# A mixture-of-experts block on one core: expert tiles in pairs, results stored by SyncE, router weights made on VectorE

## The chip, the cores and the metric

The program runs on one core of one Trainium2 chip. The metric is the device time of one execution in microseconds (us), shown as the median of three runs. The engines of a core are TensorE (PE, matrix products; PEld is its weight load), VectorE (DVE), ScalarE (ACT), GpSimd (POOL) and SyncE (SP), which only issues DMAs. Each has its own in-order queue of instructions, and they meet only at semaphores. A core has 16 DMA engines, which all its queues share.

## The reference

For 16 batches of 256 tokens of width 128 it computes, in float32:

```
x = x + 0.5 * ffn(layernorm(x))      # 64 experts, the best 8 per token
x = x + attention(layernorm(x))      # 16 heads of 64, exact softmax
x = x + 0.5 * ffn(layernorm(x))
ffn: probs = softmax(x @ gate_w.T); top 8, divided by their sum
     out = sum over experts e of  w_e * ((silu(x @ wg_e) * (x @ wu_e)) @ wd_e)
```

The gate and up products have 96 columns each for an expert, the down product has 128.

## The kernel before

**Three blocks** follow each other: `first_feed_forward`, `attention`, `experts` (the second feed-forward). At the end of each all engines meet.

**Routing.** For each batch a `Router` normalises 256 rows (`stats`, `rstd`, `norm`), forms 64 logits per token, picks the best 8 with DVE's max, and counts tokens per expert with small matmuls. Every (token, expert) pair gets a slot in a table in HBM that has a region for each expert. `place` (L188) writes the rows there: 16 indirect DMAs per batch, issued by POOL, each with 128 rows. A row holds the normalised token, its 64 unnormalised weights (`weigh`, L172, on POOL) and the inverse of their sum (L165, on DVE). `Lists` then turns the counts into tables: for each tile of 128 rows its first row in HBM, its expert's weight offset, its column.

**The expert pipeline** (`Expert`) handles one tile of 128 rows per step. In step c, PE does `turn_x(c+3)` (L335, transpose), `gate_up(c+2)` (L349), `turn_h(c+1)` (L369) and `down(c)` (L382), in that order. ACT does `take_xT(c+3)` (L341), `silu(c+2)` (L356), `take_hT(c+1)` (L375). DVE does `h(c+2)` (L362, silu times up) and `weighted(c)` (L390, which multiplies the product by weight and inverse). The rows come in by a DMA that SP issues (`load`, L324) into one of 12 slots; it waits for `weighted(c-12)`. PE, SP, DVE and ACT fetch table values into registers for 8 tiles at a time (L313).

**First feed-forward.** The batches form two halves. SP first issues the zero fills of all tables and the load of the expert weights. Batches 0 to 7 are routed, then 192 tiles of the first half run while batches 9 to 15 are routed between them, then 192 tiles of the second half. ACT stores the results (`store`, L329) at a row that the lists computed. During the second half POOL fetches the results of the first 8 batches back (L1103, 16 indirect DMAs a batch) and DVE adds them up (`fold_rows`, L543).

**Attention.** 16 batches, each in 8 steps t of two heads. PE, ACT and DVE work on scores, softmax and context. Beside it POOL fetches the results of batches 8 to 15 (L669, by `GATHER_AT`), `fold` adds them at the start of the batch named in `FOLD_AT`, and the second router runs one batch behind: DVE does `norm` at t = 2, `pick` at t = 4 and `slots` at t = 5, POOL `weigh`, `router.rstd` and 16 `place` DMAs. DVE's `slots` waits in L163 for POOL's `weigh`.

**Experts.** 320 tiles through the same pipeline. POOL writes each result tile with one indirect DMA (L1249) to the tokens' rows, and at the end SP loads them back and DVE and PE sum them.

Of the kernel before, what the change touches and what calls it, by code (L numbers as in the profile page):

```python
# [13 lines left out]
P = 128  # L14
D = 128
# [11 lines left out]
HALF = BATCH // 2  # L27
HALF_REGION = HALF * SEQ
REGION = TOKENS
SHORT_ROW, ROW = 196, 212  # L30
W_COL, INV_COL, KEY_COL, DEST_COL = D, D + E, D + E + 1, D + E + 1 + TOP_K
PICKED = -3.0e38
GU, EW = 2 * F, 2 * F + D
HALF_TILES = 192
SLOT_TILES = 320
DUMMY = SLOT_TILES * P
XG, YS, IDX_GROUP, IDX_SLOTS = 12, 8, 4, 4
REGS = 8
STORE_BEHIND = 2
BATCH_TILES = HALF_TILES // HALF  # L40


class Router:


    def __init__(self, nc, sem, tag, ps, shared, index, slot_of, long_rows):
# [9 lines left out]
        self.counted, self.weighed, self.summed = s("counted"), s("weighed"), s("summed")  # L56
        self.index_ready, self.row_ready, self.dest_ready = s("index_ready"), s("row_ready"), s("dest_ready")
        self.placed = [s(f"placed{n}_") for n in range(2)]

    CHAIN = 5  # L60
    SENT = 2 * TOP_K * 16

    def stats(self, dve, r):
        nc = self.nc
        for s in range(2):
            last = nc.vector.bn_stats(self.stats_s[:, s, :], self.xs[:, 2 * r + s, :])
        last.then_inc(self.moments, 1)
        dve.wait_ge(self.moments, 2 * r + 1)
        for s in range(2):
            last = nc.vector.bn_aggr(self.mean_var[:, s, :], self.stats_s[:, s, :])  # L70
        last.then_inc(self.moments, 1)
        dve.wait_ge(self.moments, 2 * r + 2)
        nc.vector.tensor_scalar(self.var_eps[:, :], self.mean_var[:, :, 1], LN_EPS, None, ALU.add).then_inc(self.var_ready, 1)

    def rstd(self, pool, r):
        pool.wait_ge(self.var_ready, r + 1)
        self.nc.gpsimd.tensor_tensor(self.rstd_s[:, :], self.var_eps[:, :], self.neg_half[:, 0:2], ALU.pow).then_inc(self.rstd_ready, 1)

    def norm(self, dve, r):
        dve.wait_ge(self.rstd_ready, r + 1)  # L80
        if r >= 2:
            dve.wait_ge(self.placed[r % 2], self.SENT * (r // 2))
        for s in range(2):
            last = self.nc.vector.tensor_scalar(self.xr[:, r % 2, s, 0:D], self.xs[:, 2 * r + s, :], self.mean_var[:, s, 0:1],
                                                self.rstd_s[:, s:s + 1], ALU.subtract, ALU.mult)
        last.then_inc(self.xn_ready, 1)

    def turn(self, pe, r):
        pe.wait_ge(self.xn_ready, r + 1)
        if r >= 1:  # L90
            pe.wait_ge(self.counted, r)
        for s in range(2):
            last = self.nc.tensor.transpose(self.ps[:, s * P:(s + 1) * P], self.xr[:, r % 2, s, 0:D], self.ident[:, :])
        last.then_inc(self.turned, 1)
# [18 lines left out]
    def pick(self, dve, r):  # L113
# [11 lines left out]
        if r >= 1:  # L125
            dve.wait_ge(self.weighed, r)
# [20 lines left out]
    def slots(self, dve, r, cnt):  # L147
        nc, ps, par, slot = self.nc, self.ps, r % 2, self.slot_of(r)
# [7 lines left out]
        keys = self.xr[:, par, :, KEY_COL:KEY_COL + TOP_K] if self.long_rows else self.keys  # L156
# [4 lines left out]
        nc.vector.tensor_scalar(self.index[:, r, :, :], keys[:, :, :], -1.0, None, ALU.add).then_inc(self.index_ready, 1)  # L161
        dve.wait_ge(self.weighed, r + 1)
        nc.vector.tensor_reduce(self.sums[:, :], self.xr[:, par, :, W_COL:W_COL + E], AX.X, ALU.add).then_inc(self.summed, 1)  # L163
        dve.wait_ge(self.summed, r + 1)
        nc.vector.reciprocal(self.xr[:, par, :, INV_COL], self.sums[:, :]).then_inc(self.row_ready, 1)  # L165

    def weigh(self, pool, r):
        pool.wait_ge(self.exp_done, r + 1)
        pool.wait_ge(self.mask_ready, r + 1)
        if r >= 2:  # L170
            pool.wait_ge(self.placed[r % 2], self.SENT * (r // 2))
        self.nc.gpsimd.tensor_tensor(self.xr[:, r % 2, :, W_COL:W_COL + E], self.exp_s[:, :, :], self.mask[:, :, :],  # L172
                                     ALU.mult).then_inc(self.weighed, 1)
        if self.long_rows:
            self.nc.gpsimd.tensor_scalar(self.xr[:, r % 2, :, DEST_COL:DEST_COL + TOP_K], self.dest0[:, :, :], float(r * SEQ * TOP_K),
                                         None, ALU.add).then_inc(self.dest_ready, 1)

    def place(self, pool, r, table, between):
        pool.wait_ge(self.index_ready, r + 1)
        pool.wait_ge(self.row_ready, r + 1)  # L180
        if self.long_rows:
            pool.wait_ge(self.dest_ready, r + 1)
        for n in range(2 * TOP_K):
            if n in between:
                between[n]()
            s, k = n // TOP_K, n % TOP_K
            width = ROW if self.long_rows else SHORT_ROW
            self.nc.gpsimd.indirect_dma_start(out=table, out_offset=bass.IndirectOffsetOnAxis(ap=self.index[:, r, s, k:k + 1], axis=0),  # L188
                                              in_=self.xr[:, r % 2, s, 0:width], in_offset=None).then_inc(self.placed[r % 2], 16)


class Lists:


    def __init__(self, nc, sem, tag, ps, scratch, tables, tiles, region, match):
        self.nc, self.ps, self.tiles, self.region, self.match = nc, ps, tiles, region, match
        (self.c, self.cT, self.ci, self.ni, self.n, self.start, self.end, self.expert, self.tile, self.other, self.slot,
         self.hot, self.t_expert, self.t_start, self.t_count, self.nth, self.left, self.first, self.spare, self.strict,
         self.ident) = scratch
        self.base, self.weight, self.column = tables[:3]  # L200
        self.key, self.dummy = tables[3:] if match else (None, None)
        self.to, self.offset = (None, None) if match else tables[3:]
# [20 lines left out]
    def on_dve(self, dve, cnt, cnt0):  # L223
# [10 lines left out]
        nc.vector.tensor_tensor(self.c[:, 0:E], cnt[:, :], cnt0[:, :], ALU.subtract).then_inc(self.given, 1)  # L234
        yield
# [15 lines left out]
        if not self.match:  # L251
            nc.vector.scalar_tensor_tensor(out=self.offset[:, :], in0=ps[:, N:N + E], scalar=float(P), in1=cnt0[:, :], op0=ALU.mult, op1=ALU.subtract)
# [11 lines left out]
        if not self.match:  # L264
            nc.vector.tensor_scalar(a(self.t_count), a(self.left), -1.0, 0.0, ALU.mult, ALU.max)
        step(nc.vector.scalar_tensor_tensor(out=a(self.first), in0=a(self.nth), scalar=float(P), in1=a(self.first), op0=ALU.mult, op1=ALU.add))
        if not self.match:
            step(nc.vector.scalar_tensor_tensor(out=a(self.t_count), in0=a(self.t_start), scalar=float(P), in1=a(self.t_count), op0=ALU.mult, op1=ALU.add))
# [7 lines left out]
        if not self.match:  # L276
            nc.vector.tensor_tensor(self.to[:, :], a(self.first), a(self.t_count), ALU.add)
            nc.vector.tensor_copy(self.base[:, :], a(self.left)).then_inc(self.ready, 1)
            return
# [12 lines left out]
class Expert:  # L292


    def __init__(self, nc, sem, tag, bank, buffers, tables, per_table):
        self.nc, self.tables, self.per_table = nc, tables, per_table
# [4 lines left out]
        self.xg_in = [s(f"xg_in{n}_") for n in range(XG)]  # L301
        self.sent = [s(f"sent{n}_") for n in range(YS)]
# [3 lines left out]
        self.weights, self.columns, self.from_rows, self.to_rows = {}, {}, {}, {}  # L306

    def registers(self, engine, which, c, into, top):

        if c % REGS == 0:  # L310
            table = self.tables[c // self.per_table][which]
            at = c % self.per_table
            values = self.nc.values_load_multi_w_load_instructions(  # L313
                table[0:1, at:at + REGS], engines=(engine,), min_val=0, max_val=top,
# [16 lines left out]
    def turn_x(self, pe, c):  # L331
        pe.wait_ge(self.xg_in[c % XG], 16 * (c // XG + 1))
        if c >= 2:
            pe.wait_ge(self.xT_taken, c - 1)
        self.nc.tensor.transpose(self.xT_ps[c % 2][:, 0:P], self.xg[:, c % XG, 0:D], self.ident[:, :]).then_inc(self.x_turned, 1)  # L335

    def take_xT(self, act, c):
        act.wait_ge(self.x_turned, c + 1)
        if c >= 2:
            act.wait_ge(self.gu_done, c - 1)  # L340
        self.nc.scalar.activation(self.xT[:, c % 2, :], self.xT_ps[c % 2][:, 0:P], ACT.Copy).then_inc(self.xT_taken, 1)  # L341

    def gate_up(self, pe, c):
        at = self.registers(REG.PE, 1, c, self.weights, (E - 1) * EW)
        pe.wait_ge(self.xT_taken, c + 1)
        if c >= 2:
            pe.wait_ge(self.h_ready, c - 1)
# [4 lines left out]
    def silu(self, act, c):  # L352
        act.wait_ge(self.gu_done, c + 1)
        if c >= 2:
            act.wait_ge(self.h_ready, c - 1)
# [1000 lines left out]
```

## Time and profile before

| | us |
|---|---|
| median of three runs | 2043.63 (2042.17 to 2045.03) |
| profiled execution, its own time | 2043.94 |
| its span | 2042.1 |
| first feed-forward: routing until the first load of a tile | 0 to 222.5 |
| first feed-forward: 384 expert tiles | 225.6 to 724 |
| attention | 727 to about 1525 |
| experts: 320 result tiles | 1585.5 to 1990 |

Busy time is a share of the span: PE 73%, DVE 60%, POOL 56%, ACT 51%. No engine is full over the whole; each block has its own limit. A row of a timeline gives start, duration, engine, line and operation, then in brackets how long the engine was idle before and what ended it. Granted clock is TensorE's, where 1.00 is 2.4 GHz.

### The profile page before, as it was taken

Reading aid. Unit: us, or ns where it says so; the run is one execution under the profiler, and the core shown is the slowest. Engines: PE = TensorE matmul, PEld = TensorE weight load, DVE = VectorE, ACT = ScalarE, POOL = GpSimd, SP = SyncE. Lnnn points to the kernel's source line nnn. Section 1 sums busy time; section 2 is a strip of 40 time slices with the busy share of each in tenths; the row PEclk is TensorE's granted clock in tenths of the full one; section 3 lists DMA queues with packets and bytes.
Section 4 is the critical chain, followed back from the end, with each engine's and each line's share of the span. In section 5 each row is a group of like instructions: output and inputs, shape, how many; then the busy total and the mean of one; then the engine's idle time right before and its main releaser. Section 6 shows DMA issues by size and latency. Waiting matters only on the chain. (4 is left out here: it accounts for less than half of the span.)

```text
span 2042.1 us, 42340 instructions
## 1 busy us (share of the span) xinstructions
PE 1491.5 (73%) x9306; PEld 1100.8 (54%) x9306; DVE 1216.5 (60%) x4700; ACT 1043.7 (51%) x3737; POOL 1133.7 (56%) x1228
## 2 busy tenths in 40 slices
PE   0011487888888875988888887699961888888866
PEld 0001366666667653666666665476740666666655
DVE  1113265555666664777777776688752656666654
ACT  0000365554555554666666665577740656555540
POOL 4766454553755206455555555644552777777770
PEclk9999999988999987999999998899985989999988
DMA  9999765665777611111111111111111545445539
GB/s 306 332 340 291 218 189 160 182 166 153 188 182 183 157 59 42 41 46 50 46 46 46 47 49 51 56 35 42 55 50 45 148 134 146 138 141 139 140 103 370
DMA packets 282015, 271.13 MB, mean 133 GB/s; under 512 B 35632, under 2 KB 256944, under 8 KB 279216
## 3 DMA queue, kind: packets, MB, share of 16 engines
q1 hardware_dynamic: 183328, 151.89, 26.7%
q0 software_dynamic: 43008, 91.30, 13.8%
q10 hardware_dynamic: 55440, 25.22, 4.2%
q8 instruction: 92, 1.51, 0.3%
q14 instruction: 147, 1.20, 0.2%
HBM read 121.60 MB, written 146.67 MB: 131 GB/s over the span
## 5 line engine op out<-in xcount | busy, mean ns | idle before, releaser
L1249 POOL DMA_INDIRECT y_rows<-ys,e_index x320 | 307.4, 961 | 125.2 <-issue 60.9
L188 POOL DMA_INDIRECT placed_half<-xr,index x256 | 248.8, 972 | 133.0 <-issue 79.3
L188 POOL DMA_INDIRECT placed_rows<-xr,index x256 | 261.9, 1023 | 90.5 <-issue 72.1
L844 ACT ACTIVATE prob<-bank,neg_max 128x256 f32<-128x256 f32 x512 | 237.5, 473 | 111.6 <-DVE neg_max L935 111.4
L349 PE MATMUL bank<-expert_s,z_e_xT 128*128 x768 | 216.4, 366 | 42.9 <-ACT z_e_xT L341 35.8
L935 DVE TENSOR_REDUCE neg_max<-bank 128x2 f32<-128x512 f32 x256 | 175.2, 685 | 40.4 <-PE bank L739 40.1
L362 DVE SCALAR_TENSOR_TENSOR z_e_h<-bank,z_e_silu 128x96 f32<-128x96 f32 x384 | 98.3, 256 | 159.8 <-ACT z_e_silu L356 153.2
L749 PE MATMUL bank<-ident,prob 128*128 128x128 f32 x1024 | 166.5, 286 | 34.3 <-DVE prob L945 28.7
L390 DVE TENSOR_SCALAR ys<-bank,xg 128x128 f32<-128x128 f32 x320 | 130.9, 409 | 99.5 <-DMA y_rows<-ys,e_index 46.8
L341 ACT ACTIVATE z_e_xT<-bank 128x128 f32<-128x128 f32 x384 | 106.2, 277 | 163.2 <-PE bank L335 96.6
L390 DVE TENSOR_SCALAR z_ys<-bank,z_xg 128x128 f32<-128x128 f32 x384 | 157.1, 409 | 50.6 <-issue 26.6
L349 PE MATMUL bank<-expert_s,e_xT 128*128 x640 | 173.1, 354 | 16.7 <-ACT e_xT L341 16.4
L382 PE MATMUL bank<-expert_s,z_e_hT 96*128 x768 | 180.3, 318 | 0.2
L1103 POOL DMA_INDIRECT rows_of<-y_half,index_y x128 | 123.0, 961 | 97.4 <-issue 37.8
L852 ACT ACTIVATE probT<-bank 128x512 f32<-128x512 f32 x256 | 153.7, 600 | 34.9 <-PE bank L749 20.0
L945 DVE TENSOR_SCALAR prob<-prob,row_inv 128x256 f32<-128x256 f32 x512 | 166.1, 366 | 9.0
L349 PEld LDWEIGHTS bank<-expert_s,z_e_xT 128*128 128x128 f32 x768 | 124.1, 203 | 69.1 <-issue 65.5
L749 PEld LDWEIGHTS bank<-ident,prob 128*128 128x128 f32 x1024 | 112.6, 143 | 86.5 <-DVE prob L945 46.4
L382 PE MATMUL bank<-expert_s,e_hT 96*128 x640 | 149.8, 318 | 0.1
L760 PE MATMUL bank<-probT,v_s 128*64 128x256 f32 x1024 | 148.6, 414 | 0.0
L739 PE MATMUL bank<-qk 64*128 64x256 f32 x1024 | 146.9, 406 | 0.0
L669 POOL DMA_INDIRECT rows_of<-y_half,index_y x128 | 123.3, 963 | 37.6 <-issue 37.2
(227 smaller groups left out, 3404.6 us busy)
## 6 DMA issues: line engine op xcount, KB each, us to landing
z_xg<-placed_half SPq DMA_DIRECT2D x384, 98.0 KB
xg<-placed_rows SPq DMA_DIRECT2D x320, 106.0 KB
y_half<-z_zeros SPq DMA_DIRECT2D x2, 12288.0 KB, 96.6
y_half<-z_ys ACTq DMA_DIRECT2D x384, 64.0 KB
parts<-y_rows SPq DMA_DIRECT2D x16, 1024.0 KB, 28.8
placed_half<-z_zeros SPq DMA_DIRECT2D x2, 6272.0 KB, 44.3
expert_s<-in_expert_w SPq DMA_DIRECT2D x4, 2560.0 KB, 28.0
placed_rows<-z_zeros SPq DMA_DIRECT2D x1, 6784.0 KB, 89.0
```

Source lines behind the costliest of these rows:

```text
L188: self.nc.gpsimd.indirect_dma_start(out=table, out_offset=bass.IndirectOffsetOnAxis(ap=self.index[:, r, s, k:k + 1], axis=0), in_=self.xr[ ...
L349: self.nc.tensor.matmul(self.gu_ps[c % 2][:, 0:GU], self.xT[:, c % 2, :], flat[:, bass.ds(at, GU)], start=True, stop=True).then_inc(self.g ...
L382: self.nc.tensor.matmul(self.y_ps[c % 2][:, 0:D], self.hT[0:F, c % 2, :], flat[:, bass.ds(self.weights[c % (2 * REGS)] + GU, D)], start=Tr ...
L390: self.nc.vector.tensor_scalar(self.ys[:, c % YS, :], self.y_ps[c % 2][:, 0:D], self.xg[:, c % XG, bass.ds(at + W_COL, 1)], self.xg[:, c % ...
L739: last = nc.tensor.matmul(score_ps(2 * p + hh)[:, qt * SEQ:(qt + 1) * SEQ], qk[r, p, 0, qt * P:(qt + 1) * P], qk[r, p, 1, :], start=True, ...
L749: last = nc.tensor.transpose(turn_ps[:, kt * SEQ + qt * P:kt * SEQ + (qt + 1) * P], prob[:, h % PROB_SLOTS, qt, kt * P:(kt + 1) * P], iden ...
L760: last = nc.tensor.matmul(ctx_ps[r:r + DH, 0:SEQ], v_s[:, kt, h * DH:(h + 1) * DH], probT[:, h % 4, kt, :], start=(kt == 0), stop=(kt == 1))
L844: last = nc.scalar.activation(prob[:, h % PROB_SLOTS, qt, :], score_ps(h)[:, qt * SEQ:(qt + 1) * SEQ], ACT.Exp, bias=neg_max[:, h, qt:qt + ...
L852: nc.scalar.activation(probT[:, h % 4, :, :].rearrange("p k q -> p (k q)"), turn_ps[:, :], ACT.Copy).then_inc(probT_ready, 1)
L935: nc.vector.tensor_reduce(neg_max[:, h, :], score_ps(h)[:, :].rearrange("p (t k) -> p t k", k=SEQ), AX.X, ALU.max, negate=True).then_inc(m ...
L945: last = nc.vector.tensor_scalar(prob[:, h % PROB_SLOTS, qt, :], prob[:, h % PROB_SLOTS, qt, :], row_inv[:, h, qt:qt + 1], None, ALU.mult)
L1249: nc.gpsimd.indirect_dma_start(out=y_rows, out_offset=bass.IndirectOffsetOnAxis(ap=e_index[:, c // IDX_GROUP % IDX_SLOTS, c % IDX_GROUP:c ...
```

## The change

Two tiles make a pair: every ACT instruction of the pipeline now covers two tiles, the result copy of DVE too, PE's and DVE's other instructions come twice in a row. The router's weight is multiplied into `h` (the product of silu and up), and the inverse of the sum and the factor 0.5 are multiplied into the weights on DVE when the row is made, so `weigh` on POOL is gone. The results of the first feed-forward are stored at fixed places, one DMA for a pair, by SP. The zero fill of the result tables is gone, and the fill of the second router's table stands between the two groups. `xr` has 4 buffers in place of 2. The first feed-forward folds 6 batches instead of 8, attention 10 instead of 8.

```
-SHORT_ROW, ROW = 196, 212
+SHORT_ROW, ROW = 192, 208
-XG, YS, IDX_GROUP, IDX_SLOTS = 12, 8, 4, 4
+XG, YP, IDX_GROUP, IDX_SLOTS = 12, 4, 4, 4
+XR = 4
-STORE_BEHIND = 2
+STORE_BEHIND = 4
...
+        weight = self.xr[:, at, :, W_COL:W_COL + E]
+        nc.vector.tensor_tensor(weight, self.exp_s[:, :, :], self.mask[:, :, :], ALU.mult).then_inc(self.weighed, 1)
         dve.wait_ge(self.weighed, r + 1)
+        nc.vector.tensor_reduce(self.sums[:, 0:2], weight, AX.X, ALU.add).then_inc(self.chain, 1)
+        nc.vector.tensor_scalar(self.sums[:, 2:4], self.sums[:, 0:2], 2.0, None, ALU.mult).then_inc(self.chain, 1)
+        nc.vector.reciprocal(self.sums[:, 4:6], self.sums[:, 2:4]).then_inc(self.chain, 1)
+        for s in range(2):
+            last = nc.vector.tensor_scalar(weight[:, s, :], weight[:, s, :], self.sums[:, 4 + s:5 + s], None, ALU.mult)
-    def weigh(self, pool, r):
...
-    def load(self, sp, c, table, width):
-        base = self.registers(REG.SP, 0, c, self.from_rows, table.shape[0] - P)
-        if c >= XG:
-            sp.wait_ge(self.y_ready, c - XG + 1)
-        sp.dma_start(self.xg[:, c % XG, 0:width], table[bass.ds(base, P), :]).then_inc(self.xg_in[c % XG], 16)
-    def store(self, act, c, table):
-        base = self.registers(REG.Activation, 3, c, self.to_rows, table.shape[0] - P)
-        act.wait_ge(self.y_ready, c + 1)
-        act.dma_start(table[bass.ds(base, P), :], self.ys[:, c % YS, :]).then_inc(self.sent[c % YS], 16)
+    def load(self, sp, q, table, width):
+        if q >= XG // 2:
+            sp.wait_ge(self.h_ready, q - XG // 2 + 1)
+        for c in (2 * q, 2 * q + 1):
+            base = self.registers(REG.SP, 0, c, self.from_rows, table.shape[0] - P)
+            sp.dma_start(self.xg[:, c % XG, 0:width], table[bass.ds(base, P), :]).then_inc(self.xg_in[q % (XG // 2)], 16)
+    def store(self, sp, q, first, table):
+        sp.wait_ge(self.y_ready, q + 1)
+        rows = slice(2 * P * (q - first), 2 * P * (q - first + 1))
+        sp.dma_start(table[rows, :].rearrange("(t p) d -> p t d", p=P), self.ys[:, q % YP, :, :]).then_inc(self.sent[q % YP], 16)
...
+                for g, pairs in enumerate(PAIRS_OF):
+                    sp.wait_ge(lists[g].ready, 1)
+                    wait_placed(sp, FROM[g + 1])
+                    for q in pairs:
+                        expert.load(sp, q, placed_group[g], SHORT_ROW)
+                        if q - STORE_BEHIND in pairs:
+                            expert.store(sp, q - STORE_BEHIND, pairs.start, y_group[g])
+                    for q in pairs[-STORE_BEHIND:]:
+                        expert.store(sp, q, pairs.start, y_group[g])
+                    if g == 0:
+                        clear(3, placed_rows, ROW, REGION)
...
-            GATHER_AT = [0, 0, 0, 0, 1, 2, 3, 4, 5, 6, 7, 8, 9, 9, 10, 10]
-            FOLD_AT = [GATHER_AT[2 * j + 1] + 1 for j in range(HALF)]
+            LATER = range(FOLDS_BEFORE, BATCH)
+            GATHER_AT = [0, 0, 0, 1, 2, 2, 3, 4, 4, 5, 6, 6, 7, 8, 8, 9, 10, 10, 11, 12]
+            FOLD_AT = [GATHER_AT[2 * n + 1] + 1 for n in range(len(LATER))]
```

SP's queue early in the first group of expert tiles, before. TENSOR_LOAD fetches table values, ISA forms an address, `z_xg` is the buffer of loaded rows.

```order
L313 TENSOR_LOAD z_list_0
L324 ISA
L324 DMA z_xg<-placed_half 128x196
L324 ISA
L324 DMA z_xg<-placed_half 128x196
L324 ISA
L324 DMA z_xg<-placed_half 128x196
```

The same place now; `y_group` is the table of results in HBM, `z_ys` the result buffer.

```order
L334 DMA z_xg<-placed_group 128x192
L342 DMA y_group<-z_ys 128x2x128
L334 ISA
L334 DMA z_xg<-placed_group 128x192
L334 ISA
L334 DMA z_xg<-placed_group 128x192
L342 DMA y_group<-z_ys 128x2x128
L334 ISA
L334 DMA z_xg<-placed_group 128x192
```

A store now stands between every two pairs of loads. It waits for the results of the pair four behind the one just loaded.

POOL's queue in attention, before, from the start of the block to the first batch of `place`. L657 is attention's own `rstd`, L77 the router's, L669 a fetch of results.

```order
L657 TENSOR_TENSOR rstd<-var_eps,neg_half 128x2 x2
L662 TENSOR_TENSOR xs<-xs,bias 128x256
L657 TENSOR_TENSOR rstd<-var_eps,neg_half 128x2
L662 TENSOR_TENSOR xs<-xs,bias 128x256
L669 DMA rows_of<-y_half,index_y 128x128 x32
L77 TENSOR_TENSOR r_rstd<-r_var_eps,neg_half 128x2
L657 TENSOR_TENSOR rstd<-var_eps,neg_half 128x2
L662 TENSOR_TENSOR xs<-xs,bias 128x256
L669 DMA rows_of<-y_half,index_y 128x128 x8
L172 TENSOR_TENSOR xr<-r_exp,r_mask 128x2x64
L175 TENSOR_SCALAR xr<-dest 128x2x8
L188 DMA placed_rows<-xr,index 262144x212 x14
```

The same stretch now, with the lines of the changed file.

```order
L684 TENSOR_TENSOR rstd<-var_eps,neg_half 128x2 x2
L689 TENSOR_TENSOR xs<-xs,bias 128x256
L697 DMA rows_of<-y_group,index_y 128x128 x16
L684 TENSOR_TENSOR rstd<-var_eps,neg_half 128x2
L689 TENSOR_TENSOR xs<-xs,bias 128x256
L697 DMA rows_of<-y_group,index_y 128x128 x8
L84 TENSOR_TENSOR r_rstd<-r_var_eps,neg_half 128x2
L684 TENSOR_TENSOR rstd<-var_eps,neg_half 128x2
L689 TENSOR_TENSOR xs<-xs,bias 128x256
L697 DMA rows_of<-y_group,index_y 128x128 x8
L192 DMA placed_rows<-xr,index 262144x208 x13
```

The 32 fetches at the start are now 16, then 8, with the `rstd` of the third batch between them, and the weights no longer stand ahead of `place`.

## Rows read from the trace of the kernel before

**Rows 1.** Busy time by stretch: PE, PEld, DVE, ACT, POOL, clock, DMA share, GB/s.

```profile
222.00:727.00 505.00, 415.59 (x2390) 322.64 (x2390) 300.95 (x1047) 279.43 (x1195) 249.59 (x264) 0.95 0.64 170
745.00:1334.00 589.00, 487.67 (x3405) 343.13 (x3407) 417.53 (x1401) 366.80 (x1107) 320.78 (x343) 0.93 0.14 45
```

**Rows 2.** Instructions that read the loaded tiles, first group (PE transposes, L335).

```profile
L335 PE MATMUL bank<-ident,z_xg x192: 271/274/476, 225.6 to 487.1; 128*128 128x128 f32 x192
```

**Rows 3.** Timeline of DVE, end of the second group.

```profile
723.21 0.95 DVE L390 TENSOR_SCALAR z_ys<-bank,z_xg 128x128 f32<-128x128 f32 x2 [0.38 <-PE bank L382]
```

**Rows 4.** Timeline of PE in the packed pipeline, four starts of one tile step.

```profile
468.81 0.28 PE L335 MATMUL bank<-ident,z_xg 128*128 128x128 f32 x1
468.93 0.50 PE L349 MATMUL bank<-expert_s,z_e_xT 128*128 x2
469.26 0.27 PE L369 MATMUL bank<-ident,z_e_h 128*96 128x128 f32 x1
...
469.62 0.27 PE L335 MATMUL bank<-ident,z_xg 128*128 128x128 f32 x1
```

**Rows 5.** Timeline of POOL in attention: `rstd`, one per batch of attention.

```profile
768.29 0.70 POOL L657 TENSOR_TENSOR rstd<-var_eps,neg_half 128x2 f32<-128x2 f32 x1 [22.15 <-DVE var_eps L912]
835.23 0.69 POOL L657 TENSOR_TENSOR rstd<-var_eps,neg_half 128x2 f32<-128x2 f32 x1 [15.03 <-DVE var_eps L912]
...
1218.12 0.72 POOL L657 TENSOR_TENSOR rstd<-var_eps,neg_half 128x2 f32<-128x2 f32 x1 [9.85 <-DVE var_eps L912]
...
1334.87 0.73 POOL L657 TENSOR_TENSOR rstd<-var_eps,neg_half 128x2 f32<-128x2 f32 x1 [9.84 <-DVE var_eps L912]
...
1375.75 0.72 POOL L657 TENSOR_TENSOR rstd<-var_eps,neg_half 128x2 f32<-128x2 f32 x1 [10.85 <-DVE var_eps L912]
```

**Rows 6.** Experts: POOL's indirect DMAs, ns min/median/max, first and last start.

```profile
L1249 POOL DMA_INDIRECT y_rows<-ys,e_index x320: 957/962/1007, 1585.5 to 1989.1; - x160
```

**Rows 7.** Groups by line and shape, 230 to 470 us: h and silu.

```profile
L362 DVE SCALAR_TENSOR_TENSOR z_e_h<-bank,z_e_silu 128x96 f32<-128x96 f32 x176 | 45.0, 255 | 73.2 <-ACT z_e_silu L356 70.1 <-PE bank L369 2.1
L356 ACT ACTIVATE z_e_silu<-bank 128x96 f32<-128x96 f32 x176 | 44.0, 250 | 20.9 <-PE bank L349 19.7
```

**Rows 8.** Instructions that write the context copy of attention, ns min/median/max.

```profile
L953 DVE COPY ctxT<-bank x128: 408/424/427, 753.6 to 1511.0; 128x256 f32<-128x256 f32 x128
```

**Rows 9.** Chain of waits where the experts block starts: start, us, what.

```profile
1576.06 0.52 SPq L313
...
1576.77 0.34 SPq L324
...
1577.31 2.05 DMA xg<-placed_rows
```

**Rows 10.** DMA issues: size, median us to landing.

```profile
xs<-in_x SPq DMA_DIRECT2D x1, 128.0 KB, 2.4
```

**Rows 11.** Timeline from the first tile load, SP.

```profile
222.52 38.48 SPq L324 DMA_DIRECT2D z_xg<-placed_half  x34
```

**Rows 12.** Timeline of the start: the second x load lands, fill, POOL.

```profile
1.75 1.92 SPq L1047 DMA_DIRECT2D placed_half<-z_zeros  x1
...
9.90 0.49 DVE L66 BATCH_NORM_STATS2 r_stats<-xs 128x6 f32<-128x128 f32 x2 [4.17 <-DMA xs<-in_x]
...
31.36 1.24 POOL L188 DMA_INDIRECT placed_half<-xr,index  x1 [18.80 <-DMA placed_half<-z_zeros]
```

**Rows 13.** Timeline of POOL, end of routing of the first eight batches.

```profile
194.75 0.97 POOL L188 DMA_INDIRECT placed_half<-xr,index  x1 [6.43 <-issue]
...
213.66 0.96 POOL L188 DMA_INDIRECT placed_half<-xr,index  x1 [0.30 <-issue]
```

**Rows 14.** Waits in three stretches of attention: total us, times, longest.

```profile
DVE rows_of L543 <- DMA rows_of<-y_half,index_y: 17.0, 1, 17.0
...
DVE r_sums L163 <- POOL xr L172: 31.7, 6, 5.3
...
DVE r_sums L163 <- POOL xr L172: 30.7, 2, 15.4
```

More of the change, by code:

```diff
@@ L61, with stats @@
+        self.placed = [s(f"placed{n}_") for n in range(XR)]
+    CHAIN = 8
     SENT = 2 * TOP_K * 16
-    def stats(self, dve, r):
+    def stats(self, dve, first, batches, done):
         nc = self.nc
-        for s in range(2):
[L66 to L85, printed above, removed]
+        rows = slice(2 * first, 2 * (first + batches))
@@ new lines, in stats @@
+        for row in range(rows.start, rows.stop):
+            last = nc.vector.bn_stats(self.stats_s[:, row, :], self.xs[:, row, :])
+        last.then_inc(self.moments, 1)
+        dve.wait_ge(self.moments, 2 * done + 1)
+        for row in range(rows.start, rows.stop):
+            last = nc.vector.bn_aggr(self.mean_var[:, row, :], self.stats_s[:, row, :])
+        last.then_inc(self.moments, 1)
+        dve.wait_ge(self.moments, 2 * done + 2)
+        nc.vector.tensor_scalar(self.var_eps[:, rows], self.mean_var[:, rows, 1], LN_EPS, None, ALU.add).then_inc(self.var_ready, 1)
@@ new lines, in rstd, with norm @@
+    def rstd(self, pool, first, batches, done):
+        rows = slice(2 * first, 2 * (first + batches))
+        pool.wait_ge(self.var_ready, done + 1)
+        self.nc.gpsimd.tensor_tensor(self.rstd_s[:, rows], self.var_eps[:, rows], self.neg_half[:, rows], ALU.pow).then_inc(self.rstd_ready, 1)
+    def norm(self, dve, r, made):
+        dve.wait_ge(self.rstd_ready, made)
+        if r >= XR:
+            dve.wait_ge(self.placed[r % XR], self.SENT * (r // XR))
+        for s in range(2):
+            row = 2 * r + s
+            last = self.nc.vector.tensor_scalar(self.xr[:, r % XR, s, 0:D], self.xs[:, row, :], self.mean_var[:, row, 0:1],
+                                                self.rstd_s[:, row:row + 1], ALU.subtract, ALU.mult)
@@ L178, in place @@
[L178 to L185, printed above, removed]
+        if self.long_rows:
+            nc.vector.tensor_scalar(self.xr[:, at, :, DEST_COL:DEST_COL + TOP_K], self.dest0[:, :, :], float(r * SEQ * TOP_K), None, ALU.add)
+        dve.wait_ge(self.exp_done, r + 1)
@@ new lines, in slots, with place @@
+        nc.vector.reciprocal(self.sums[:, 4:6], self.sums[:, 2:4]).then_inc(self.chain, 1)
+        dve.wait_ge(self.chain, r * self.CHAIN + 8)
+        for s in range(2):
+            last = nc.vector.tensor_scalar(weight[:, s, :], weight[:, s, :], self.sums[:, 4 + s:5 + s], None, ALU.mult)
+        last.then_inc(self.row_ready, 1)
+    def place(self, pool, r, table, first, stop):
+        if first == 0:
+            pool.wait_ge(self.index_ready, r + 1)
+            pool.wait_ge(self.row_ready, r + 1)
+        for n in range(first, stop):
@@ L331, in turn_x @@
[L331 to L341, printed above, removed]
@@ new lines, in down @@
+    def down(self, pe, q):
+        pe.wait_ge(self.hT_taken, q + 1)
+        if q >= 2:
+            pe.wait_ge(self.y_ready, q - 1)
+        flat = self.expert_s[0:F, :, :].rearrange("p e f -> p (e f)")
+        for n in range(2):
+            at = self.weights[(2 * q + n) % (2 * REGS)]
+            last = self.nc.tensor.matmul(self.y_ps[q % 2][:, n * D:(n + 1) * D], self.hT[0:F, q % 2, n * P:(n + 1) * P],
+                                         flat[:, bass.ds(at + GU, D)], start=True, stop=True)
+        last.then_inc(self.y_done, 1)
@@ L677, in _ @@
                 for b in range(BATCH):
-                    if b == 1:
-                        router.rstd(pool, 0)
+                    halves = [t for t in range(len(GATHER_AT)) if GATHER_AT[t] == b]
+                    for t in halves[:-1]:
+                        gather(t)
                     if b + 2 < BATCH:
@@ new lines, in first_feed_forward, with group_of, routed @@
+            FOLD_EVERY = 13
+            LIST_ROOM = 12
+            def group_of(r):
+                return next(g for g in range(len(GROUPS)) if r < FROM[g + 1])
+            def routed(g):
+                first, stop = (BEFORE if g == 0 else FROM[g + 1]), (FROM[g + 2] if g < LAST else FROM[g + 1])
+                count = max(stop - first, 1)
+                each = (len(PAIRS_OF[g]) - LIST_ROOM) // count
+                return {PAIR_FROM[g] + each * n: first + n for n in range(stop - first)}
@@ L1257, in _ @@
                 pe.wait_ge(lists.ready, 1)
-                for c in range(-3, SLOT_TILES):
-                    expert.on_pe(pe, c, TILES_OF)
+                for q in range(-3, PAIRS_HERE.stop):
+                    expert.on_pe(pe, q, PAIRS_HERE)
                 for b in range(1, BATCH, 2):
```

594 lines of the change are left out of this document (298 added, 296 removed).

## The prediction

> **What bounds the kernel now.** I read the page first, then busy time by stretch, the timelines, the waits and the chain, because no engine is full over the whole and each block has its own limit. The expert tiles of the first feed-forward fill 505 us; there PE is busy for 82%, ACT for 55% and the DMA engines for 64% [rows 1]. 192 tiles take 261.5 us in the first group [rows 2], and all 384 take from 225.6 to 724.2, 498.6 us, or 2.60 us for two tiles [rows 2, 3]. One step of PE, packed and at full clock, is 0.81 us (468.81 to 469.62), so 1.62 us for two [rows 4]: an averaged 1 us of each two tiles is waiting, register fetches and routing. Before the first tile POOL sets the pace with 128 indirect DMAs. In attention a batch takes 40.9 us when nothing disturbs it, 47.9 us while POOL also fetches results, and 58.4 us twice [rows 5]. In the experts block POOL's 320 DMAs stand 1.265 us apart (403.6 us for 319 distances) without a hole [rows 6].
>
> **The expert pairs: the term that decides.** What is gone: ACT issues no stores and needs three instructions for two tiles. But in this stretch ACT has slack already. What is new stands in SP's queue. Before, the load of tile c waited for tile c-12, 9 steps ahead of its use. Now the load of pair q stands behind the store of pair q-5, which waits for the result copy of pair q-5. PE uses pair q in its step q-3, the step that also makes the result of q-3. So there is a loop: result of q-5, store, two loads, transpose of q, result of q-3. It spans two steps, and two periods T cannot be shorter than it.
>
> From the transpose of pair q to the result copy of q-3: two transposes 0.24, the first gate-up 0.33, the second 0.50 to its end, so 1.07 [rows 4]. Then silu on 192 columns: 0.25 for 96 [rows 7], and a column costs about 1.06 ns, since 255 and 424 ns are 96 and 256 columns on DVE [rows 7, 8], so 0.35 and 0.03 to start. DVE's queue has h(q-1) ahead of the copy: 2 x 0.255 [rows 7] and 0.04 to start; then the copy of 256 columns, 0.42 [rows 8]. The sum is 2.42, less a little overlap: 2.40 us.
>
> From there to the next transpose: the store's issue 0.34, a wait and an address 0.26, the first load's issue to the second's 0.54, and the landing after that [rows 9]. The landing is 2.05 us in a quiet moment [rows 9]; a 128 KB load took 2.4 [rows 10]; the first tile load, issued at 222.52 and used at 225.6, took 3.1 [rows 2, 11]. I take 2.5, near the middle row, since the DMA share here stays near two thirds. That makes 3.64, and 2T = 6.04, T = 3.02. Every fourth pair SP fetches registers, 0.52 [rows 9], and PE does too (I take the same); both stand in the loop: 1.04 / 4 = 0.26 if all of it shows. T = 3.25 rounded down a little. Lower end: landing 2.05 and the fetches hidden, 2T = 5.59, T = 2.79. Upper end: landing 3.1 and the fetches in full, T = 3.57, and 0.05 for a lower clock after gaps, 3.62.
>
> The Trainium skill ("DMA: Bandwidth & Descriptors", section "Anatomy of one DMA") gives a fixed cost of about 2.0 us plus bytes over 436 GB/s, so an estimate of 2.2 us for a load; the quiet row agrees within 0.2. By it T would be 3.13 and the whole 23 us shorter than below; it says nothing against the loop, since the fixed part is what the loop pays.
>
> 192 pairs at 3.25 are 624 us. Seven batches routed between them, the second lists and six folds cost most of the 27 us by which the first group of 192 tiles was slower than the second (261.5 against about 234, from three steps after its last transpose at 487.0 to 724.2 [rows 2, 3]); much of it now falls into waits. I take 22. 646 - 498.6 = **+147**. The last fold, which stood behind the last copy, is now far ahead of the end: **-3**.
>
> **Between the groups.** The fill of the second router's table now stands in SP's queue between the last store of one group and the first load of the next. The fill at the start ran from 9.9, when the x load ahead of it on the same queue had landed, to 31.4 [rows 12]: 21.5 us for 8192 rows of 784 bytes. With 832 bytes it is 22.8, and 1.9 us to issue [rows 12], 0.3 for the store, 3 until the first pair lands. PE, DVE and ACT have nothing to do in it, since all pairs are done. About 28, and a pipeline of pairs fills and drains a little longer: **+29** (24 to 34). The waits on lists and on `place` are over by then.
>
> **The start.** The fill of the first table no longer stands behind the large x load: 31.4 becomes about 24.5. POOL from 31.4 to 214.6 is 128 x 1.26 = 161.3, one stop of 6.4 beside the lists, and 15.6 for `rstd` and `weigh` between the DMAs [rows 12, 13]. The last part shrinks to 2. Then 8 us passed until the first load [rows 11], in which the last rows landed under the traffic of the fills; the largest fills go or move, so I take 3.5, an estimate between the 2.4 of a small load [rows 10] and half of 8. The first load is at 198 in place of 222.5: **-24** (-18 to -28).
>
> **Attention.** DVE waited in L163 for POOL's `weigh`: 5.3 us in each batch with fetches and 15.4 twice; and once 17.0 for 32 fetches that POOL could start only after the `rstd` at 768.3 [rows 5, 14]. The product is now DVE's own, and 16 fetches stand ahead of that `rstd`. A batch with a fold is then 47.9 - 5.3 = 42.6, which 58.4 - 15.4 = 43.0 confirms. DVE gets five more small operations, at most 0.255 each [rows 7], 1.3 us, of which I let 0.8 show. POOL has up to 32 DMAs in a batch, 40.5 us of its 43.5, alternating with 24, so its `rstd` comes in time. From 768.3 to 1334.9 there are 11 batches, 566.6 us [rows 5]. Now 8 with a fold at 43.5 and 3 without at 41.7: 473. **-93** (-105 to -70, the latter if POOL comes late with half of its `rstd`).
>
> **Experts.** POOL's DMAs stay, 1.265 apart; two tiles give it 2.53 us, PE needs 1.62, and no store stands in SP's queue. A result slot pair comes free when POOL has six more tiles to write, 7.6 us, longer than any landing above. Only the first result comes later: **+4**.
>
> Sum: 2042.1 + 147 - 3 + 29 - 24 - 93 + 4 = 2102. The execution lies 1.8 above its span and 0.3 above the median, so **2104 us**.
>
> **Rivals.**
> 1. *The loop is short enough, and the kernel gets faster.* Without the pairs the sum is -87, so it decides at 192 T + 22 - 498.6 = 87, T = 2.94. With T = 2.79, the lower end, pairs cost +59 and the time is 2016. For it: the quiet landing of 2.05, and that fetches can lie under waits. Against it: the DMA share of 0.64. Chance 0.18.
> 2. *The loop does not exist*, SP runs ahead and pairs go at PE's pace with routing, about 2.1: 1880. Only if the queue order were not kept. 0.02.
> 3. *Landing is slow*, since store and loads share one queue: T = 3.62, 2175. For it: the 3.1 us. 0.12.
> 4. *POOL comes late in attention*, because 32 DMAs fill a batch: 46 us more there, 2150. Against: the 24 in between. 0.05.
> 5. *DVE's new operations stop POOL.* POOL stood for 6.43 us while DVE made the lists [rows 13]; if each of the five new operations stopped it for its duration, the first eight batches would grow by 10: 2114. 0.08. [...]
>
> **How the numbers follow.** The forecast with T from 2.95 to 3.45 has 0.55 and its own range is 2047 to 2142. The range for 8 in 10 reaches to rival 1 and rival 3: **2015 to 2180**. A change under 0.2%, 4 us, can't be told from none. Faster 0.20 (rivals 1 and 2), same 0.03 (the edge of the forecast), slower 0.77.
>
> **What would show it.** In the profile after: results of a pair 3.25 us apart; PE idle ahead of the transposes with the load's DMA as releaser, about 1.4 us a pair; SP waiting for the result copy. A hole of 25 to 30 us with only DMA traffic between the groups. The first tile load near 198. No wait of DVE for POOL in attention, batches of 41 to 44 us. POOL's DMAs in the experts block 1.265 apart. Wrong would be: PE waiting for ACT or DVE and not for loads, or batches of attention still near 48.

## The result, and the profile after

| kernel | median us | range | runs |
|---|---|---|---|
| before | 2043.4 | 2042.2 to 2045.0 | 4 |
| changed | 2099.6 | 2097.9 to 2101.3 | 4 |

The ratio is 1.0275, 95% interval 1.0257 to 1.0292: the change costs 56 us. Within one execution of each kernel (spans 2042.1 and 2097.0) the difference splits at three events: the issue of the first tile load, the end of the last result copy of the first feed-forward, and the first result DMA of the experts block.

| stretch | before | after | difference | forecast |
|---|---|---|---|---|
| start to first load | 222.5 | 192.1 | -30 | -24 |
| expert tiles, with what lies between the groups | 501.6 | 681.0 | +179 | +147 - 3 + 29 = +173 |
| attention, to the first result DMA of the experts | 861.3 | 764.4 | -97 | -93 |
| experts and the end | 456.6 | 459.5 | +3 | +4 |

The events of before are in [rows 3, 6, 11]. The changed kernel's are in the lists of instructions by line (ns shortest/median/longest, then first and last start in us):

```profile
L418 DVE COPY z_ys<-bank x192: 411/415/425, 203.3 to 872.7; 128x256 f32<-128x256 f32 x192
...
L334 SPq DMA_DIRECT2D z_xg<-placed_group x384: 332/333/17248, 192.1 to 865.5; - x192
...
L1296 POOL DMA_INDIRECT y_rows<-ys,e_index x320: 965/969/997, 1637.5 to 2043.7; - x160
```

Busy time by stretch (PE, PEld, DVE, ACT, POOL, granted clock, DMA share, GB/s) for the first group, the gap, the second group:

```profile
194.70:530.00 335.30, 221.40 (x1236) 193.60 (x1237) 129.81 (x518) 123.85 (x331) 119.17 (x124) 0.86 0.45 130
530.00:560.00 30.00, 0.73 (x6) 0.57 (x5) 3.59 (x13) 0.00 (x0) 17.82 (x19) 0.55 0.94 300
560.00:873.00 313.00, 201.28 (x1152) 173.02 (x1151) 113.10 (x368) 96.46 (x288) 73.06 (x78) 0.90 0.42 115
```

Against [rows 1] everything in the tile stretches is emptier: PE is busy for 66% and 64% (82% before) and the DMA engines for 0.45 and 0.42 (0.64). When all shares fall, the time goes into waiting on one another. The groups of the page and the waits of SP's queue say on what:

```profile
L349 PE MATMUL bank<-ident,z_xg 128*128 128x128 f32 x384 | 94.5, 333 | 294.2 <-DMA z_xg<-placed_group 262.7
```

```profile
SPq L342 <- DVE z_ys L418: 343.9, 178, 7.8
```

The 262.7 us hold one wait that is not the loop's, the 59.3 us ahead of the very first pair, as the waits from 194 to 530 show (total, times, longest):

```profile
PE bank L349 <- DMA z_xg<-placed_group: 161.3, 67, 59.3
```

So PE waits some 203 us for rows between pairs, 1.06 a pair, and SP, which has to fetch them, waits 343.9 us for results. That is the loop, seen from two engines. One turn of it, from the timeline (start, duration):

```profile
716.09 0.44 PE L349 MATMUL bank<-ident,z_xg 128*128 128x128 f32 x2
...
718.32 0.41 DVE L418 COPY z_ys<-bank 128x256 f32<-128x256 f32 x1
...
720.61 0.69 PE L349 MATMUL bank<-ident,z_xg 128*128 128x128 f32 x2 [2.60 <-DMA z_xg<-placed_group]
...
721.09 1.49 PE L365 MATMUL bank<-expert_s,z_e_xT 128*128 x4
...
723.65 0.54 PE L349 MATMUL bank<-ident,z_xg 128*128 128x128 f32 x2
...
723.90 0.42 DVE L418 COPY z_ys<-bank 128x256 f32<-128x256 f32 x1 [0.27 <-PE bank L410]
...
724.35 0.38 SPq L342 DMA_DIRECT2D y_group<-z_ys  x1
...
724.92 0.87 SPq L334 DMA_DIRECT2D z_xg<-placed_group  x2
...
727.53 0.44 PE L349 MATMUL bank<-ident,z_xg 128*128 128x128 f32 x2 [2.02 <-DMA z_xg<-placed_group]
```

Follow it from 720.61: transposes; result copy ends at 724.32 (3.71 later); store at 724.35; two loads to 725.79; next transposes at 727.53 (3.21 after the copy). That is 6.92 us for two pairs, which run close together (720.61, 723.65) and then wait together. The gate-ups at 721.09 take 1.49 us: this is the lower of TensorE's two clock levels, 1.2 GHz, just behind a wait of 2.60 us. In the turn before, at the full level, transposes to copy took 2.64 us (716.09 to 718.73).

**Pairs** were 3.47 us apart in the first group (result copies from 203.3 to 533.42, 95 distances) and 3.21 in the second (567.90 to 872.7).

**Between the groups**, in the timeline:

```profile
533.42 0.42 DVE L418 COPY z_ys<-bank 128x256 f32<-128x256 f32 x1
533.86 0.36 SPq L342 DMA_DIRECT2D y_group<-z_ys  x1
534.26 0.47 SPq L1088 DMA_DIRECT2D placed_rows<-z_zeros  x1
536.42 24.09 SPq L334 DMA_DIRECT2D z_xg<-placed_group  x10
...
559.75 0.66 PE L349 MATMUL bank<-ident,z_xg 128*128 128x128 f32 x2 [29.27 <-issue]
...
567.90 0.42 DVE L418 COPY z_ys<-bank 128x256 f32<-128x256 f32 x1
```

From copy to copy 34.5 us pass, with the fill on the DMA engines (share 0.94) and PE at almost nothing.

**Attention**: POOL's `rstd`, from the third to the fourteenth batch:

```profile
915.91 0.73 POOL L684 TENSOR_TENSOR rstd<-var_eps,neg_half 128x2 f32<-128x2 f32 x1 [2.42 <-DVE var_eps L941]
...
1380.55 0.72 POOL L684 TENSOR_TENSOR rstd<-var_eps,neg_half 128x2 f32<-128x2 f32 x1 [7.60 <-DVE var_eps L941]
```

That is 464.6 us for the 11 batches that took 566.6 in [rows 5], and DVE's waits for POOL's product [rows 14] are gone from the list.

### The profile page after: what moved, and what is told of

Read it like the earlier page. It is cut to its first block and busy times, and to the rows that moved or that the text cites. A ratio compares the mean times of both kernels' runs of the same rounds, so it can differ in the third digit from the quotient of the medians.

```text
span 2097.0 us, 36739 instructions
## 1 busy us (share of the span) xinstructions
PE 1435.5 (68%) x9306; PEld 1134.0 (54%) x9306; DVE 1143.9 (55%) x4536; ACT 916.2 (44%) x2681; POOL 1109.7 (53%) x1171
## 5 line engine op out<-in xcount | busy, mean ns | idle before, releaser
L192 POOL DMA_INDIRECT placed_group<-xr,index x256 | 246.7, 964 | 246.0 <-DVE xr L181 156.7
L384 DVE SCALAR_TENSOR_TENSOR z_e_h<-bank,z_xg,z_e_silu 128x96 f32<-128x96 f32 x384 | 104.1, 313 | 471.3 <-ACT z_e_silu L376 372.0
L349 PE MATMUL bank<-ident,z_xg 128*128 128x128 f32 x384 | 94.5, 333 | 294.2 <-DMA z_xg<-placed_group 262.7
L873 ACT ACTIVATE prob<-bank,neg_max 128x256 f32<-128x256 f32 x512 | 237.6, 473 | 33.7 <-DVE neg_max L964 32.4
L356 ACT ACTIVATE z_e_xT<-bank 128x256 f32<-128x256 f32 x192 | 73.7, 384 | 399.2 <-PE bank L349 398.9
L349 PEld LDWEIGHTS bank<-ident,z_xg 128*128 128x128 f32 x384 | 47.8, 161 | 324.4 <-DMA z_xg<-placed_group 234.9
L697 POOL DMA_INDIRECT rows_of<-y_group,index_y x160 | 153.7, 961 | 46.9 <-issue 45.9
L1155 POOL DMA_INDIRECT rows_of<-y_group,index_y x96 | 90.9, 947 | 156.9 <-DVE xs L572 99.8
L365 PEld LDWEIGHTS bank<-expert_s,z_e_xT 128*128 128x128 f32 x768 | 148.4, 228 | 31.7 <-issue 30.9
L418 DVE COPY ys<-bank 128x256 f32<-128x256 f32 x160 | 67.7, 423 | 159.3 <-DMA y_rows<-ys,e_index 133.7
L365 PE MATMUL bank<-expert_s,e_xT 128*128 x640 | 144.3, 351 | 8.4 <-issue 4.7
L410 PE MATMUL bank<-expert_s,z_e_hT 96*128 x768 | 136.4, 307 | 0.1
```

Source lines behind the costliest of these rows:

```text
L349: last = self.nc.tensor.transpose(self.xT_ps[q % 2][:, n * P:(n + 1) * P], self.xg[:, (2 * q + n) % XG, 0:D], self.ident[:, :])
L365: last = self.nc.tensor.matmul(self.gu_ps[q % 2][:, n * GU:(n + 1) * GU], self.xT[:, q % 2, n * P:(n + 1) * P], flat[:, bass.ds(at[n], GU) ...
L697: nc.gpsimd.indirect_dma_start(out=rows_of[:, j % 2, s, k, :], out_offset=None, in_=y_group[g], in_offset=bass.IndirectOffsetOnAxis(ap=ind ...
L873: last = nc.scalar.activation(prob[:, h % PROB_SLOTS, qt, :], score_ps(h)[:, qt * SEQ:(qt + 1) * SEQ], ACT.Exp, bias=neg_max[:, h, qt:qt + ...
```

## Experiments

### The distance between load and store

Three runs change one number, and one moves the stores to another engine.

```diff
-STORE_BEHIND = 4
+STORE_BEHIND = 3      # and 5, and 6
```

Of 3: 

> One number of the changed kernel: STORE_BEHIND 3 in place of 4, so the load of pair q stands behind the store of pair q-4, and the loop (result copy, store, two loads, transposes, result copy) spans one step and not two. Theory (the queue order makes a loop): in the changed kernel 192 pairs take 3.26 to 3.49 us each, so the loop is 6.5 to 6.9 us long; over one step a pair takes all of it, 6.3 (it loses the crowding of two pairs) to 6.9: 192 x 3.0 to 3.5 more, 2100 + 580 to 670 = 2680 to 2770 us. Rival (the pairs are slow because of their own work: addressed columns, register fetches, a lower clock, slower landings): the order of one queue moves little, 2090 to 2150.

Of 5: 

> STORE_BEHIND 5 in place of 4: the loop spans three steps. Theory: 6.5 / 3 = 2.2 us per pair in place of 3.38 on average, 192 x 1.2 = 230 less, 1870 us (1850 to 1900). Rival (slow by their own work): 2085 to 2105. Second rival (the four result slots become the limit, because the store of a pair now leaves one load later): between, 1950 to 2050.

Of 6: 

> STORE_BEHIND 6: the loop spans four steps, 6.5 / 4 = 1.63, no longer than PE's own work for a pair (two steps of 0.81 and its fetches). Theory: the pairs go at PE's pace with routing, about 2.0 us, 192 x 1.35 = 260 less than the changed kernel, 1840 us (1820 to 1870), a little under the run with 5. Rival (own work): 2085 to 2105. If the result slots become the limit it is slower than the run with 5.

```diff
 def _(sp):
                     for q in pairs:
                         expert.load(sp, q, placed_group[g], SHORT_ROW)
-                        if q - STORE_BEHIND in pairs:
-                            expert.store(sp, q - STORE_BEHIND, pairs.start, y_group[g])
-                    for q in pairs[-STORE_BEHIND:]:
-                        expert.store(sp, q, pairs.start, y_group[g])
 def _(act):
                     for q in range(pairs.start - 3, pairs.stop):
                         expert.on_act(act, q, pairs)
+                        if q - 1 in pairs:
+                            expert.store(act, q - 1, pairs.start, y_group[g])
...
+                    expert.store(act, pairs[-1], pairs.start, y_group[g])
```

> The changed kernel with one thing undone: ScalarE issues the store of each pair (of pair q-1 at the end of its step q), SyncE only the loads. Theory (the loop closes only through SyncE's queue): the loads run ahead by the row slots alone, the pairs go as in the run with STORE_BEHIND 6 or a little faster (2.13 us a pair there), 1850 us (1830 to 1875). Rival (stores and loads compete in the DMA engines, whoever issues them): landings stay long and it is 1900 to 2000.

| stores | steps in the loop | median us | us per pair, 1st / 2nd group | steps x 2nd group | SP waits for results |
|---|---|---|---|---|---|
| SP, 3 behind | 1 | 2798.9 (one run) | 7.08 / 6.94 | 6.9 | 1050.9 |
| SP, 4 behind (changed) | 2 | 2099.6 | 3.47 / 3.21 | 6.4 | 343.9 |
| SP, 5 behind | 3 | 1922.4 (1921.1 to 1925.0) | 2.52 / 2.30 | 6.9 | 154.7 |
| SP, 6 behind | 4 | 1861.9 (1859.6 to 1864.1) | 2.20 / 1.97 | 7.9 | 82.7 |
| ACT | none | 1823.5 (1821.4 to 1826.6) | 2.12 / 1.81 | | |

The theory holds: the product of steps and period stays at 6.4 to 6.9 us until, at four steps, the pairs reach a pace that the loop no longer sets alone. Between the first four only the order in one queue differs, and from 3 to 6 behind it is worth 937 us. The rival, pairs slow by their own work, needed all of them near 2100. The result slots were not the limit either: the run with 6 is faster than the run with 5. That it is SP's queue and not stores against loads in the DMA engines is shown by ACT's run: same transfers, 276 us less. Its pairs take 2.12 and 1.81 us, where two tiles took 2.60 before: once the loop is open, the new pipeline is faster than the old one. The ratio of this run to the kernel before is 0.892 [0.891, 0.894].

Three sizes missed. The run with 3 should have ended by 2770, the run with 5 by 1900, and ACT's run was 6.5 us faster than the lower end of its range, 1830; 16 of its 38 us against the run with 6 are a shorter gap between the groups (18.2 and 33.7 us, see the fill below). For 3, the timeline and busy time have the reason:

```profile
999.84 0.69 PE L349 MATMUL bank<-ident,z_xg 128*128 128x128 f32 x2 [4.13 <-DMA z_xg<-placed_group]
...
1003.13 0.42 DVE L418 COPY z_ys<-bank 128x256 f32<-128x256 f32 x1 [0.27 <-PE bank L410]
1003.59 0.38 SPq L342 DMA_DIRECT2D y_group<-z_ys  x1
1004.16 0.85 SPq L334 DMA_DIRECT2D z_xg<-placed_group  x2
...
1007.15 0.69 PE L349 MATMUL bank<-ident,z_xg 128*128 128x128 f32 x2 [4.06 <-DMA z_xg<-placed_group]
```

```profile
300.00:1300.00 1000.00, 462.98 (x1720) 393.10 (x1721) 191.28 (x673) 171.55 (x447) 183.40 (x192) 0.56 0.24 68
```

At a granted clock of 0.56 nearly every turn has the long first leg, 3.71 us. The work behind these waits of 4.1 us runs at the lower level as well. The second leg is 3.60 us in this turn, which has POOL's fetches beside it. For 5 the product 6.9 is above the 6.5 that I had divided by three, and the first group, which carries the routing, is slower still.

### How much of the loop is the clock

Transposes of the identity, which nobody reads, fill PE's wait: 4 ahead of each pair in the changed kernel, 12 with STORE_BEHIND 3.

```diff
     def turn_x(self, pe, q):
-        self.loaded(pe, q)
         if q >= 2:
             pe.wait_ge(self.xT_taken, q - 1)
+        if self.per_pair == 16:
+            for _ in range(4):
+                self.nc.tensor.transpose(self.xT_ps[q % 2][:, 2 * P:3 * P], self.ident[:, :], self.ident[:, :])
+        self.loaded(pe, q)
```

> The changed kernel (STORE_BEHIND 4) with four transposes of the identity, whose result nobody reads, on PE ahead of the wait for each pair's rows. In the trace of the changed kernel the leg from the transposes of a pair to the result copy took 2.64 us at full clock (716.09 to 718.73) and 3.71 at half clock (720.61 to 724.32), and the granted clock was 0.80 to 0.91 in these stretches. Theory (the waits cost twice, as waits and by the clock behind them): the clock rises to 0.95 or more and up to 1.07 us goes from the loop of those turns that had the low clock, a third to half of 192: 192 x 0.3 x 1.07 / 2 = 30 to 60 us less, of which the four extra transposes (0.4 us where no wait hides them) give some back: 2050 to 2085. Rival (the clock costs nothing, since the wait for rows grows by what the engine saves): 2095 to 2130.

> STORE_BEHIND 3 with twelve such transposes ahead of each pair's wait. There the loop spans one step, the granted clock was 0.56 and one turn 7.31 us: 3.71 from the transposes to the end of the result copy, 3.60 to the next transposes. PE waited 4.1 us in it, longer than the twelve transposes (2.3 us at full clock). Theory: at full clock the first leg is 2.64, so 1.07 x 192 = 205 less, 2799 - 205 = 2594 us (2570 to 2660), granted clock near 1. Rival (the leg isn't set by the clock): 2790 to 2830.

The changed kernel went to 2082.9 (2078.9 to 2095.1), 17 us less. The ratios to the kernel before, 1.0174 [1.0152, 1.0195] and 1.0275 [1.0257, 1.0292], lie apart. The clock was 0.92 in both groups (0.86 and 0.90 without), and not the 0.95 that was expected; it is read from the execution of 2095.1, the slowest of the four. With 3 behind, the one run of each kernel went from 2799 to 2715. More work on PE and less time: the sign supports the clock's part, and the rival (nothing gained, or a loss) falls. The size of the second missed its 2570 to 2660, since the clock rose only half way:

```profile
812.50 1.48 PE L349 MATMUL bank<-ident 128*128 128x128 f32 x12
```

```profile
300.00:900.00 600.00, 378.31 (x2151) 341.90 (x2150) 121.18 (x469) 111.99 (x294) 122.70 (x128) 0.79 0.27 79
```

Twelve took 1.48 us and not 2.3, so PE still stood idle for about 2 us a turn. From 0.56 to 0.79 the share of time at the full level goes from about 0.12 to 0.58 (1.0 is all, 0.5 none); 0.46 x 192 x 1.07 = 94 us, against 84 measured. The Trainium skill ("TensorE: Matmul & The Clock Gate", section "HAM oscillation — how this bites in real kernels") describes a matmul kernel whose work between two waits for DMA is shorter than the waits, and in which each burst starts at the low clock again. The run with 3 agrees, with its 0.56.

### The fill between the groups

```diff
                 for n in range(1, len(GROUPS)):
                     clear(n, placed_group[n], SHORT_ROW, REGIONS[n])
+                clear(3, placed_rows, ROW, REGION)
...
-                    if g == 0:
-                        clear(3, placed_rows, ROW, REGION)
```

> The changed kernel with the 6.7 MB fill of placed_rows issued at the start, behind the fill of the second group's table, and not between the groups. Theory: the hole of 30 us between the groups (PE idle from 530 to 560) shrinks to one load and the filling of the pipeline, 3 to 5 us, and the start loses nothing since the DMA share there is 0.2 to 0.6 after 60 us and POOL's issue sets the pace: 25 less, 2074 us (2068 to 2082). Rival: the fill slows the landing of POOL's first rows and the expert weights, and the start grows by 10 to 20: 2085 to 2095.

It gave 2085.8 (2071.0 to 2089.7): 14 us less by the medians, outside the range of the theory and inside the rival's. The four times scatter widely: the ratio to the kernel before is 1.0178 [1.0131, 1.0225], which against 1.0275 [1.0257, 1.0292] allows 7 to 33 us. The start lost nothing (first result copy 203.5, against 203.3), so the rival's reason is wrong although its number fits. In the timeline the gap of 34.5 us between the result copies is now 13.3:

```profile
527.71 0.42 DVE L418 COPY z_ys<-bank 128x256 f32<-128x256 f32 x1
...
541.00 0.41 DVE L418 COPY z_ys<-bank 128x256 f32<-128x256 f32 x1
```

But the second group took 316.0 us (541.00 to 857.0) in place of 304.8. So 21 us went at the gap and 11 came back; the first group was 6 shorter. In the changed kernel 19 of POOL's fetches ran while PE stood idle; now all but 2 of them run beside pairs. In the changed kernel the loads of the stretch with fetches (568 to 660) landed in a median of 2.3 us, those of the whole second group in 2.0. But a loop of two steps pays such a 0.3 once in two pairs, and 17 more fetches beside pairs, at 1.25 us each, cover some 7 pairs: an estimate of 1 us, not 11. Part can be the scatter of executions: in the run with the product on POOL, below, the first feed-forward is that of the changed kernel, and its groups took 325.6 and 308.5 us against 330.1 and 304.8. The cause of the 11 us stays open. With a looser order they should mostly vanish:

> STORE_BEHIND 6 and the fill of placed_rows at the start. Alone they gave 1862 and 2086 us against 2100. With the fill alone the gap between result copies of the two groups fell from 34.1 to 12.9 us, but 11 us came back in the second group, where the loop took the time. Theory: with the loop open nothing gives it back, 20 us under 1862: 1842 (1835 to 1850). Rival (what came back was the POOL fetches, of which some 26 run in the hole, and which slow the pairs beside them whatever their loop): 1848 to 1860.

1838.0 (1834.9 to 1842.4), 24 less than without the fill moved, as expected (gap 33.7 to 12.2, second group 186.9 to 190.3: 3.4 us came back). With ACT's stores:

> ScalarE issues the pair stores, and the fill of placed_rows stands at the start. Alone they gave 1823 and 2086 us, and with STORE_BEHIND 6 the fill gave 24 less (1862 to 1838). Theory: 1823 - 22 = 1801 us (1795 to 1808), faster than both kernels. Rival (the fetches that ran in the hole now run beside faster pairs and slow them): 1808 to 1820.

1816.9 (1810.7 to 1820.5), 6.6 less, not 22. The number lies in the rival's range, but its reason does not hold: the second group took 171.1 us, against 172.0 without the move. I had taken the gap for granted. With the stores gone from SP's queue, SP reached the fill some pairs before the group's end (its issue is at 387.65, the last result copy at 405.20), and the gap was only 18.2 us; it fell to 10.2, and these 8 us are the gain within the scatter. The ratio to the kernel before is 0.8883 [0.8866, 0.8900], 229 us less: the best version tried.

### The product of the weights in attention

In attention alone POOL makes the product again, behind the last fetches of the batch and ahead of its place DMAs.

```diff
+        if not self.long_rows:
+            nc.vector.tensor_tensor(weight, self.exp_s[:, :, :], self.mask[:, :, :], ALU.mult).then_inc(self.weighed, 1)
...
                     if b >= 1:
+                        router.weigh(pool, b - 1)
                         router.place(pool, b - 1, placed_rows, 0, 13)
```

> The changed kernel, but in attention GpSimd makes the product of exponentials and mask, ahead of its 16 place DMAs and behind the last 8 fetches of the batch, as in the kernel before; all else (order of fetches, four row slots, normalisation on DVE) stays. Theory (the 102 us won in attention are the waits of DVE for this product): each batch with a fetch ahead of it waits some 5 us again, 13 of them, so 50 to 90 us more, 2165 us (2150 to 2190). Rival (the gain came from the new order of the fetches and the spread of the folds): under 15 us more, 2100 to 2115.

2179.0 (2177.2 to 2186.7), 79 us more than the changed kernel. In its waits the line of [rows 14] is back:

```profile
DVE r_sums L177 <- POOL xr L192: 69.5, 12, 6.8
```

12 waits of 5.8 us on average are 69.5 of the 79. Most of the win in attention is this product. Between the third and the fourteenth `rstd` this run takes 538.0 us (915.10 to 1453.15), so 73 of the 102 us won there come back. The other 29 are left to what else changed in attention, the order and number of fetches first; no run took that apart.

### The weight multiplied into h

```diff
-        at = [self.registers(REG.DVE, 2, c, self.columns, E - 1) for c in (2 * q, 2 * q + 1)]
...
-  scalar=self.xg[:, (2 * q + n) % XG, bass.ds(at[n] + W_COL, 1)],
+  scalar=self.xg[:, (2 * q + n) % XG, W_COL:W_COL + 1],
```

> STORE_BEHIND 6, and h multiplies by a fixed column of the row (the weight of expert 0 for every tile, so the output has wrong weights) instead of an addressed one; DVE fetches no registers in either feed-forward. It measures the price of the weight in the product. Theory: in the pipelined stretches DVE waits for silu and has room, so only the fetches that stand beside the routing chains show: 0 to 10 us less than 1862, 1855. Rival (DVE sets the pace of the open loop): 96 fetches of half a us and 384 times 0.06 us go, 40 to 70 less, 1790 to 1820.

The kernel leaves out the choice of the column, so its results are wrong; only its time counts. 1850.8 (1844.3 to 1854.3) against 1861.9, 11 us less: just beyond the 0 to 10 of the theory, far from the rival. The addressed weight costs little here. That this is because DVE waits for `silu` anyway is argued.

## Why the prediction held, and where it did not

- **The loop** is as described: PE waits for the load's DMA, SP for the result copy, and the number of steps it spans sets the period. The forecast was T = 3.25 and 22 us on top, together 646 us for 192 pairs or 3.36 each; the two groups had 3.47 and 3.21. PE's idle time ahead of the transposes was put at about 1.4 us a pair and is 1.06.
- **Two terms of that sum were mis-sized, and cancelled; that the period came out right is in part luck.** The leg from transposes to result copy was put at 2.40 us: it is 2.64 at full clock and 3.71 at the lower one, which followed waits. I had 0.05 for "a lower clock after gaps", as the upper end alone; the clock was 0.86 and 0.90 in the groups. The leg from the copy to the next transposes was put at 3.64, and is 3.21 in the turn shown: I took a landing of 2.5 us, and the median was 2.0, the quiet 2.05 of [rows 9]. The Trainium skill ("DMA: Bandwidth & Descriptors", section "Anatomy of one DMA") had led to an estimate of 2.2, nearer than what I chose, though that section's formula is for DMAs that GpSimd issues and these are SyncE's. Here fewer bytes were moving than before (DMA share 0.45, not 0.64), because the loop itself slows the traffic (with 6 behind the share was 0.70 in the first group); I had carried the old share over. That the landing is shorter for this reason is argued; in the run with 3, at a share of 0.24, the median is 2.0 as well. Corrected alone, the second leg would have put the forecast 41 us lower (0.43 / 2 x 192). So the condition of rival 1, the quiet landing, came true, and the kernel was still slower, because the first leg was longer. The slow landing of rival 3 didn't occur.
- **Between the groups**: +29 forecast. The gap of 34.5 us holds one ordinary distance between copies, 3.3, so it adds 31. Of it 21 are the fill itself, since 13.3 stay without it: the landing of the first pair and the filling of the pipeline are the other 10, where the forecast had about 4 for both.
- **The start**: -24 forecast, -30 measured. POOL's first place DMA is at 22.42, 2 us earlier than forecast, and its last of the eight batches at 188.61. From the first to the end of the last are 167.2 us, 5.9 more than 161.3, where I had 8.4 for the stop and the rest of `rstd`. From there to the first load (192.1) are 2.5, where I had 3.5.
- **Attention**: 473 us forecast for the 11 batches, 464.6 measured. That is 42.2 a batch against 43.0. Outside these batches the row of the table holds 5 us more than before. Rival 4 (POOL late) didn't occur.
- **Experts**: +3 against +4 is luck. The +4 were for a later first result, and that came: from the block's first load to its first result DMA are 12.0 us, 8.7 before. But these 3.3 stand in the row of attention. The +3 of the last row are mostly the 320 result DMAs, which take 406.2 us and not 403.6, and I had put that at nothing.
- **Rival 5** would have needed longer stops of POOL at the start; the start was shorter than forecast instead.

## What to carry to other kernels

When loads and stores share an in-order queue, write down for each load which store stands ahead of it, which step makes that store's data, and which step uses the load: the difference in steps divides the whole round trip (here 6.4 to 6.9 us over 1, 2, 3 steps). No engine's busy time showed it. One more step of distance, or another engine for the stores, needed no buffer more here. And a fill or another large transfer belongs where its queue has nothing urgent behind it; but look first how large the hole really is in the version to be changed.

## What was not expected of the hardware

- A wait costs PE twice: 2.64 us of chained work became 3.71 at the lower clock level behind waits of 2.6 to 4.1 us, and work without a use, put into the waits, made the whole 17 us shorter, and 84 with 3 behind (one run each).
- A DMA issue can hold its engine: behind the fill of 6656 KB (itself issued in 0.47 us) a tile load's issue took 17.25 us where the median is 0.33.
